# Constant matmuls on TensorE ahead of and between the embedding products of a fused attention and FFN block

### What is the reference?

```python
# per core: x is 256 x 512, emb is 512 values
scale, shift = split(emb @ W_emb + b_emb)            # W_emb 512 x 1024
xn  = rms_norm(x, g_norm) * (1.0 + scale) + shift
q, k, v = split_heads(xn @ W_qkv)                    # 16 heads of 32, W_qkv 512 x 1536
attn = softmax(rms_norm(q, g_q) @ rms_norm(k, g_k).T * 32 ** -0.5)
o = attn @ v
y = o + o @ W_out                                    # W_out 512 x 512
h = silu(bitlinear(y, w1)) * bitlinear(y, w3)        # activations to 8 bits, weights to -1, 0, 1; hidden 1408
out = x + bitlinear(h, w2)
```

### What was edited?

TensorE's list gets four steps `warm k`, each of k matmuls of a 128x128 by a 128x256 operand in bf16. Both operands are the tile `ones`, which is written once at the start; the result goes to a bank that its first user overwrites later. The steps wait for no semaphore. The other lists, the loads and all other steps stay.

```diff
     "pe": """
-        emb 2 / sum_e 2 / emb 1 / turn_x 2 / turn_x 1 / turn_x 0 / sum_e 1 / emb 0 / qb 4 / qb 5 / turn_x 3 / sum_e 0
+        warm 28 / emb 2 / warm 5 / sum_e 2 / warm 10 / emb 1 / warm 9 / turn_x 2 / turn_x 1 / turn_x 0 / sum_e 1 / emb 0
+        qb 4 / qb 5 / turn_x 3 / sum_e 0 / qa 4 / qa 5 / qa 12 / qa 13 / emb 3 / qb 9 / qb 8 / qa 9 / sum_e 3 / qb 13
...
+WARM_BANK = max(range(8), key=lambda b: min([ORDER["pe"].index(s) for s in ORDER["pe"] if b in [BANK[u] for u in uses_of(s)]]))
...
+        ones_b = ones[:, :].bitcast(BF16)
...
             def step(name, k):
-                if name == "turn_x":
+                if name == "warm":
+
+                    for _ in range(k):
+                        pe.matmul(bank[WARM_BANK][:, 0:2 * P], ones_b[:, 0:P], ones_b, start=True, stop=True)
+                elif name == "turn_x":
```

More of the change, by code:

```diff
@@ L65 @@
     "pe": """
-        emb 2 / sum_e 2 / emb 1 / turn_x 2 / turn_x 1 / turn_x 0 / sum_e 1 / emb 0 / qb 4 / qb 5 / turn_x 3 / sum_e 0
[L67 to L75, removed]
+        warm 28 / emb 2 / warm 5 / sum_e 2 / warm 10 / emb 1 / warm 9 / turn_x 2 / turn_x 1 / turn_x 0 / sum_e 1 / emb 0
+        qb 4 / qb 5 / turn_x 3 / sum_e 0 / qa 4 / qa 5 / qa 12 / qa 13 / emb 3 / qb 9 / qb 8 / qa 9 / sum_e 3 / qb 13
+        qa 8 / qa 11 / qb 12 / qa 10 / qb 10 / qb 15 / qb 11 / qa 14 / qb 14 / qa 15 / qa 7 / qa 0 / qb 7 / qa 1 / qa 6
+        qb 6 / qa 2 / qa 3 / qb 2 / qb 3 / qb 1 / qb 0 / v 6 / v 7 / turn_qk 2 / turn_qk 3 / v 5 / v 4 / smax 3 / v 3
+        turn_qk 0 / v 1 / smax 2 / turn_qk 1 / v 0 / smax 1 / v 2 / total 1 / turn_m 1 / smax 0 / st 3 / st 2 / turn_m 0
+        pv 3 / st 0 / total 0 / den 3 / den 2 / st 1 / den 0 / pv 2 / pv 0 / den 1 / pv 1 / proj 3 / proj 2 / proj 1
+        proj 0 / total 2 / proj 7 / proj 5 / proj 4 / turn_y 0 / proj 6 / gate_up 2 / gate_up 0 / gate_up 3 / gate_up 1
+        turn_y 1 / gate_up 4 / gate_up 5 / gate_up 6 / gate_up 11 / gate_up 10 / gate_up 7 / gate_up 8 / gate_up 9
+        turn_h 2 / turn_h 0 / gate_up 12 / turn_h 1 / gate_up 13 / out 2 / out 1 / out 0 / turn_h 6 / turn_h 5
+        turn_h 4 / out 6 / out 5 / turn_h 3 / out 4 / out 3
     """,
```

### What did one profiled run look like?

How to read it: one execution, slowest core, us unless ns; L and a number is a source line. 1 busy time by engine, 2 the same in 40 slices (tenths; PEclk the granted TensorE clock), 3 DMA queues, 4 the chain that set the end, 5 groups by cost and what they waited for, 6 DMA issues and landing times.

```text
span 88.4 us, 1744 instructions; the slowest of 8 cores (87.6 to 88.4 us)
## 1 busy us (share of the span) xinstructions
PE 74.0 (84%) x558; PEld 43.7 (49%) x558; DVE 64.7 (73%) x154; ACT 55.8 (63%) x92; POOL 20.4 (23%) x24
## 2 busy tenths in 40 slices
PE   0006889999989999999985999999789999999950
PEld 0002385874858854555484576654143456463510
DVE  4031575293497878798999969979995899999830
ACT  4101343213565899177487889999937999997700
POOL 5000003300850000000050009859728600000000
PEclk9999999999999999999999999999999999999999
DMA  2979899999999999997059989000000000000033
GB/s 24 319 172 317 279 322 301 364 311 343 329 363 308 364 307 324 303 358 295 37 138 301 253 284 325 22 7 0 0 0 0 0 0 0 0 4 0 7 119 119
DMA packets 5192, 16.17 MB, mean 183 GB/s; under 512 B 576, under 2 KB 1216, under 8 KB 5056
## 3 DMA queue, kind: packets, MB, share of 16 engines
q1 hardware_dynamic: 5040, 15.99, 57.0%
q10 hardware_dynamic: 144, 0.07, 0.3%
HBM read 15.54 MB, written 0.52 MB: 182 GB/s over the span
## 4 chain that ended last, share of the span: by engine, by line
PE 65%; DVE 13%; DMA 8%; issue 5%; ACT 4%; DVEq 1%; SPq 1%; ACTq 0%
PE bank L760 8%; DMA x_in<-in_x 8%; PE bank L719 7%; PE bank L642 7%; PE bank L782 6%; PE bank L626 5%; PE bank L624 4%; PE bank L732 4%; PE bank L630 4%; PE bank L668 4%; PE bank L692 4%; DVE top L910 4%; PE bank L590 2%; PE bank L654 2%; PE bank L600 2%
## 5 line engine op out<-in xcount | busy, mean ns | idle before, releaser
L444 POOL TENSOR_SCALAR w_int<-w_raw,w_scale 128x1408 int16<-128x1408 f32 (+1 forms) x9 | 13.4, 1499 | 11.1 <-DVE w_scale L951 7.4
L910 DVE TENSOR_REDUCE top<-bank 128x2 f32<-128x512 f32 x16 | 9.9, 683 | 1.1 <-PE bank L668 1.0
L760 PE MATMUL bank<-w_raw,y_t 128*128 128x512 bf16 (+3 forms) x56 | 10.2, 333 | 0.0
L600 PE MATMUL bank<-emb_sb,pack_sb 128*32 128x256 f32 x32 | 4.0, 583 | 7.0 <-DMA emb_sb<-in_w_emb 7.0
L527 ACT ACTIVATE junk<-w_raw 128x1408 int8<-128x1408 f32 x7 | 9.6, 1373 | 0.0
L518 ACT ACTIVATE probs_t<-bank 128x512 f32<-128x512 f32 x16 | 8.4, 607 | 1.4 <-PE bank L701 1.3
L642 PE MATMUL bank<-w_qkv_raw,x_mod 128*128 128x512 f32 x16 | 8.1, 606 | 0.0
L939 DVE TENSOR_REDUCE abs_part<-w_raw 128x1 f32<-128x1536 f32 (+2 forms) x5 | 8.0, 1599 | 0.0
L538 ACT ACTIVATE w_raw<-w_int 128x1408 bf16<-128x1408 int16 (+2 forms) x6 | 8.0, 1348 | 0.0
L732 PE MATMUL bank<-wout_raw,x_mod 128*128 128x512 f32 x16 | 7.7, 612 | 0.0
L626 PE MATMUL bank<-w_qkv_hi,x_lo 128*128 128x512 f32 x16 | 7.3, 457 | 0.4 <-DVE x_lo L855 0.4
(11 more groups left out here) (116 smaller groups left out, 150.2 us busy)
## 6 DMA issues: line engine op xcount, KB each, us to landing
w_raw<-in_w SPq DMA_DIRECT2D x8, 704.0 KB, 17.1
w_qkv_raw<-in_w_qkv SPq DMA_DIRECT2D x12, 256.0 KB, 12.8
w_raw<-in_w SPq DMA_DIRECT2D x3, 768.0 KB, 8.3
emb_sb<-in_w_emb SPq DMA_DIRECT2D x4, 512.0 KB, 8.8
wout_raw<-in_w_out SPq DMA_DIRECT2D x1, 1024.0 KB, 21.6
x_in<-in_x SPq DMA_DIRECT2D x2, 256.0 KB, 5.0
w_raw<-in_w SPq DMA_DIRECT2D x1, 512.0 KB, 9.9
out<-x_in SPq DMA_DIRECT2D x4, 128.0 KB, 1.8
```

What stands on the lines that cost most here:

```text
L444: pool.tensor_scalar(int_piece(k), flat(src), w_scale[:, m:m + 1], 0.0, ALU.mult, ALU.add)\
L760: ins = pe.matmul(bank[BANK[name, k]][:, 0:width], y_t[:, q, t * P:(t + 1) * P], w[:, q, lo:lo + width], start=(q == 0), stop=(q == KC - 1))
L910: dve.tensor_reduce(top[:, half, t, HD * r:HD * r + 2], halves(bank[BANK["smax", k]][:, :]), AX.X, ALU.max, negate=True).then_inc(empty[BA ...
```

### How fast was the old version?

| quantity | before |
|---|---|
| median of three runs | 90.66 us (90.28 to 90.86) |
| profiled execution: its own time / span of the slowest core | 90.22 us / 88.4 us |
| spans of the eight cores | 87.6 to 88.4 us |
| granted TensorE clock, mean of a core | 0.999 to 1.000 |
| TensorE busy | 74.0 us (84%) |
| VectorE busy | 64.7 us (73%) |
| ScalarE busy | 55.8 us (63%) |
| chain that ended last: PE, DVE, DMA | 65%, 13%, 8% |

### What was predicted before the run?

The prediction took slow TensorE itself to bound the kernel from 11.48 to 22.65 us. 90.66 less 4.2 us for the faster clock plus 0.8 us for waits on loads gave 87.3 us, range 86.1 to 88.9.

### Did it help?

Change in run time: -3.7%.

With the constant matmuls the kernel takes 87.34 us, the median of four executions (86.79 to 88.11), against 90.47 us for the kernel before (four executions, 90.16 to 90.86). The ratio is 0.963, with a 95% interval of 0.955 to 0.971: 3.1 us faster.

What follows compares the result with a forecast made beforehand.

Steps and rivals of the forecast that it cites:

- TensorE is slow for ten microseconds though the page shows full clock: Before the last embedding group: 128x512 steps take 0.43 us at 17.53 us, 0.23 at 22.06; 1.2 against 2.4 GHz.
- The 28 at the start make TensorE fast, and the 24 others only have to fit into the pauses: Before 6.77 us, 28 matmuls take about 6 us; 24 at 0.11 us, 2.6 us, fit into pauses until 11.48 us.
- The fillers delay nothing; the transposes still start at 11.48 us: Start of the transposes of normalized x: it hangs on VectorE and stays at 11.48 us despite the added matmuls.
- The rest begins 4.2 us earlier: From 11.48 to 20.52 us, 9.04 us of TensorE become 4.5; ScalarE, VectorE and an embedding load keep back 0.3.
- The loads of the later weights take back 0.8 us: After W_out, landing near 44.2 us regardless: VectorE's sums wait for w2, ScalarE's run close to w1 and w3; 0.8 us lost.
- The way to the other side: Before the transposes: TensorE not fast, 24 fillers take 5.1 us, transposes about 2.5 us late, 93.2 us; slower by over 1%: 0.07.

### Why was the prediction right, and where its parts were off?

The time, 87.3 us forecast and 87.34 measured, is right, and so is the cause: TensorE at 2.4 instead of 1.2 GHz between the transposes and the last embedding group. The kernel before ran its 128x512 steps at 0.43 us until about 21 us; the changed one runs them at 0.23 us from the first. That the two numbers agree so closely is partly luck, because the loss behind the fast stretch was put in the wrong place, as the fifth point says. Constant matmuls that load the same weights but move 8 columns, and are over much sooner, left the steps at 0.43 us until 19 to 23 us. That fits the Trainium skill, "TensorE: Matmul & The Clock Gate", section "What's actually happening": "the default state is throttled, and activity releases the throttle."

Point by point:

- *TensorE is slow for ten microseconds though the page shows full clock.* Right. With the 28 at the start alone the same row shows 0.50 from 11 to 21 us on one core, with the very durations that the kernel before has under a reading of 1.00. So in these traces the row is no measurement before its first change. The same page of the Trainium skill, section "Seeing it yourself", warns against trusting single clock events; this trace agrees, with 1.00 in the row beside steps of 0.43 us.
- *The 28 at the start make TensorE fast, and the 24 others only have to fit into the pauses.* This is the weak step. The prediction took a clock once raised for a clock kept, and treated the 24 as a cost of 2.6 us to be hidden. They are what holds the gain. With the 28 alone the clock rose, fell at about 11 us and came back at about 21 us: 90.98 us, no gain (ratio 1.004, 0.9996 to 1.008). With the 24 alone the ratio was 0.974. Not all are needed to hold the early clock: without the last nine it stayed up on all eight cores of the profile. It also counted two pauses of TensorE between the first embedding group and the transposes; the trace has three, of 0.70, 0.20 and 0.65 us.
- *The fillers delay nothing; the transposes still start at 11.48 us.* Slightly off. They start at a median of 11.8 instead of 11.4 us. Counted from ScalarE's first work on x, which takes out the landing of x, the median is 3.4 instead of 3.05 us, and on one of the eight cores the chain that ended last goes through the constant matmuls. On the slowest core it is 3.04 us in both kernels, so they delay nothing there.
- *The rest begins 4.2 us earlier.* Right in the median of the cores: the v projection starts at 26.74 instead of 30.85 us, 4.1 us. On the slowest core it is 3.1 us (27.90 instead of 30.98).
- *The loads of the later weights take back 0.8 us.* This term has the wrong place. On the slowest core of the profiled execution nothing is lost behind the start of the v projection: from there to the end it takes 57.4 us, as before. The difference to 4.2 us arises before it. ScalarE begins on x at 9.75 us on this core, 1.3 us later than on the slowest core of the kernel before (7.4 to 8.5 us on the other seven), and the chain that ended last goes back to the third embedding chunk, which lands at 14.28 us. From the transposes to the v projection this core gains 4.4 us (15.1 instead of 19.5); less 1.3 are the 3.1 measured. Why its x landed late is open, and it may be chance. The waits that the term was made of do exist. ScalarE waits 0.5 to 2.9 us for pieces of w1 and w3 on every core, against none before, VectorE 0.2 to 1.8 us for w2 on seven cores, against 0.2 and 0.5 on two, and on two cores TensorE waits 0.9 and 1.3 us behind ScalarE. But one of these two has the shortest span of all, 82.9 us, and over the eight cores the part behind the start of the v projection is longer by 0.3 us in the mean (57.46 against 57.18). On another chip they cost more: with the same constant work in half the instructions that part took 58.7 us on the slowest core. The spread of the spans, 0.8 us before and 2.4 after, is no effect of the change that these runs show: other executions of the kernel before have 0.6 to 2.9 us.
- *What the prediction did not have.* TensorE has a new wait that nothing in the profile ends, 0.3 to 0.6 us on five cores, and 0.36 us of it lie in the chain of the slowest core. It is worth little: with half as many constant instructions it was gone from all eight cores and the time was the same (ratio 0.9645 against 0.963). And a late piece of w1 or w3 can cost the clock again: in the full change on another chip one core waited 2.16 us behind ScalarE, its granted clock fell to 0.50 for about 3 us, and its span was 87.2 us where the others had 84.2 to 86.1.
- *The way to the other side, fillers at 0.21 us each with transposes 2.5 us late,* was half seen with the 24 alone: ten fillers took 2.29 us and the transposes began at 13.94 us on one core (12.7 to 15.5 us on the eight). It did not end at 93 us because the clock had risen by the transposes; that kernel was still faster than before.

The main cause in one line: the clock raised ahead of the first load and held through three pauses brings the v projection forward by 4.1 us in the median of the cores and by 3.1 on the slowest, and these 3.1 are what the time shows.

### What carries over to other kernels?

Judge TensorE's clock by the duration of one repeated shape, not by the row of the granted clock, and ask not only when it rises but what holds it up in the pauses: warming without holding gave nothing here. Where an engine becomes 4 us earlier, look at what the others read next from memory: here W_out kept its time (44.5 against 44.2 us), and an engine that takes its steps in order passes the wait for a piece on. Look at the chain of waits before giving such a wait a price, though; the core with the longest one was the fastest here. Put constant work into few wide instructions rather than many narrow ones: 26 matmuls of 512 columns gave the ratio of 52 with 256 without the waits that nothing ends, and 104 with 8 columns had the most of them.

### What did the runs show of the hardware that was not expected?

- With the 28 matmuls at the start alone, a clock that had risen fell on all eight cores at 9.6 to 12.3 us, after a stretch with short matmul groups between waits (busy 1.28 us in 3 on one core). It rose again only at 18.7 to 21.4 us, although TensorE was busy without a break from about 12 us.
- The clock also fell behind a single late wait of TensorE, on one core each of two profiles: after 2.68 us without the last nine (granted clock 0.50 from 46 to 48 us, 1.13 us for a group that takes 0.71), and after 2.16 us in the full change. Waits of 0.9 and 1.3 us at the same place, in the first profile of the full change, left it up.
- More instructions on TensorE's list can bring waits that no semaphore explains, far behind the place where they were added: none on eight cores with no, 24, 26 or 28 added matmuls, 0.3 to 0.6 us on three cores with 43 and on five with 52 (three in a second profile), and 0.6 to 2.8 us on all eight with 104. What TensorE waits for there, the profile does not show.
